# Adding the query and key bias inside the matmul accumulation, and transposing out of PSUM

## The edit

The add of the bias on VectorE (line 1019) goes, and VectorE transposes the queries and keys from their PSUM bank. The bias enters the bank by one more matmul per tile, of 64 contraction rows and 512 columns, ahead of the three passes: two of the 64 rows of its weights are ones, and the rows beside them hold the bias rounded to fp32r and the remainder. GpSimd builds these two operands once, ahead of its first residual; the first query matmul waits for them, a later one for the transpose of the tile before.

```diff
--- before.py
+++ after.py
@@ -182,6 +182,9 @@
         ssum = sb("ssum", [P, NH])
         Ebd = sb("Ebd", [P, NH, BT, S])
         bv_all = sb("bv_all", [P, DC, P])
+        bias_qk = sb("bias_qk", [2 * S, 2 * D], F32R)
+        bias_from = sb("bias_from", [2 * S, P], F32R)
+        one_row = sb("one_row", [2 * S, P])
         AT = sb("AT", [P, DC, P])
 
         X2 = sb("X2", [P, D])
@@ -294,12 +297,13 @@
         wh_ready = sem("wh_ready")
         wl_ready = sem("wl_ready")
         qkv_done = sem("qkv_done")
-        qk_ready = sem("qk_ready")
         qkt_ready = sem("qkt_ready")
         qbd_ready = sem("qbd_ready")
         v_ready = sem("v_ready")
         vp_ready = sem("vp_ready")
         bv_ready = sem("bv_ready")
+        bias_step = sem("bias_step")
+        bias_ready = sem("bias_ready")
         bo_ready = sem("bo_ready")
         s_done = sem("s_done")
         mx_ready = sem("mx_ready")
@@ -540,6 +544,16 @@
                                         f32c("own").rearrange("p (b s) -> p b s", b=BT).unsqueeze(1).broadcast_to([P, NP, BT, S]),
                                         ALU.mult).then_inc(qbd_ready, 1)
 
+            nc.gpsimd.memset(one_row[:, :], 0.0).then_inc(bias_step, 1)
+            pool.wait_ge(bias_step, 1)
+            for r in range(2):
+                nc.gpsimd.memset(one_row[r * S:r * S + 1, :], 1.0).then_inc(bias_step, 1)
+            pool.wait_ge(bias_step, 3)
+            nc.gpsimd.tensor_copy(bias_from[:, :], one_row[:, :]).then_inc(bias_ready, 1)
+            nc.gpsimd.tensor_copy(bias_qk[:, :], row("bqk")[0:2 * S, :]).then_inc(bias_step, 1)
+            pool.wait_ge(bias_step, 4)
+            nc.gpsimd.tensor_tensor(bias_qk[S:2 * S, :], row("bqk")[S:2 * S, :], bias_qk[S:2 * S, :].bitcast(F32), ALU.subtract).then_inc(bias_ready, 1)
+            pool.wait_ge(bias_ready, 2)
             pool.wait_ge(bo_ready, 1)
             residual(0)
 
@@ -1014,13 +1028,9 @@
             def queries(t):
 
                 if later(t, 1):
-                    dve.wait_ge(qkt_ready, t)
+                    dve.wait_ge(qbd_ready, t)
                 dve.wait_ge(qkv_done, t + 1)
-                nc.vector.tensor_tensor(QK[:, :], bank[2][:, :], row("bqk"), ALU.add).then_inc(qk_ready, 1)
-                if later(t, 1):
-                    dve.wait_ge(qbd_ready, t)
-                dve.wait_ge(qk_ready, t + 1)
-                nc.vector.transpose(QKT[:, :, :, :].rearrange("p a b c -> p (a b c)"), QK[:, :]).then_inc(qkt_ready, 1)
+                nc.vector.transpose(QKT[:, :, :, :].rearrange("p a b c -> p (a b c)"), bank[2][:, :]).then_inc(qkt_ready, 1)
 
             def scores(t):
 
@@ -1357,16 +1367,20 @@
                 last.then_inc(xat_done, 1)
 
             def qkv(t):
+                if later(t, 1):
+                    pe.wait_ge(qkt_ready, t)
+                else:
+                    pe.wait_ge(bias_ready, 2)
+                nc.tensor.matmul(bank[2][:, :], bias_from[:, :], bias_qk[:, :], start=True, stop=False)
                 pe.wait_ge(xt_ready, t + 1)
                 if later(t, 1):
-                    pe.wait_ge(qk_ready, t)
                     pe.wait_ge(v_ready, t)
                 passes = [(x, w, c) for x, w in ((XTh, wh_qkv), (XTh, wl_qkv), (XTl, wh_qkv)) for c in range(DC)]
                 for to, part in ((bank[2][:, :], slice(0, 2 * D)), (bank[3][:, 0:D], slice(2 * D, 3 * D))):
                     for k, (x, w, c) in enumerate(passes):
                         if k == 2 * DC:
                             pe.wait_ge(xtl_ready, t + 1)
-                        last = nc.tensor.matmul(to, x[:, c, :], w[:, c, part], start=k == 0, stop=k == len(passes) - 1)
+                        last = nc.tensor.matmul(to, x[:, c, :], w[:, c, part], start=k == 0 and part.start > 0, stop=k == len(passes) - 1)
                 last.then_inc(qkv_done, 1)
 
             def scores(t):
```

## The program it belongs to

```python
xn = x * jax.lax.rsqrt(jnp.mean(x * x, axis=-1, keepdims=True) + EPS) * norm_w
q = (xn @ Wq.T + bq).reshape(B, T, H, hd).transpose(0, 2, 1, 3)
k = (xn @ Wk.T + bk).reshape(B, T, H, hd).transpose(0, 2, 1, 3)
v = (xn @ Wv.T + bv).reshape(B, T, H, hd).transpose(0, 2, 1, 3)
scores = jnp.einsum('bhqd,bhkd->bhqk', q, k) * scale
...
attn = jax.nn.softmax(scores, axis=-1)
out = jnp.einsum('bhqk,bhkd->bhqd', attn, v)
out = out.transpose(0, 2, 1, 3).reshape(B, T, D)
out = out @ Wo.T + bo
return xn + out
```

## Baseline

| what | value |
|---|---|
| time, median of 3 runs | 373.55 us (372.53 to 374.79) |
| the profiled execution's own time | 372.67 us |
| its span in the trace | 370.9 us |
| busy share PE, DVE, ACT, POOL | 75%, 69%, 54%, 70% |
| chain that ended last, by engine | PE 38%, DVE 27%, ACT 12%, issue 11%, POOL 4% |
| POOL L537, 128x512 elements | 16 times, 1039 ns each |
| POOL L539, 128x1024 elements | 16 times, 2382 ns each |
| PE L1369 (queries, keys, values) | 128 of its matmuls on XTh, mean 358 ns |

### One profiled run, no edit

The page is one execution under the profiler, slowest core; times in us unless marked ns, Lnnn a source line. Parts: engine busy times, 40 slices in busy tenths (PEclk is TensorE's granted clock), DMA queues, the critical chain, the costliest instruction groups (busy, mean ns, idle before and its releaser), DMA issues.

```text
span 370.9 us, 8216 instructions
## 1 busy us (share of the span) xinstructions
PE 279.7 (75%) x2609; PEld 239.6 (65%) x2609; DVE 255.2 (69%) x676; ACT 199.2 (54%) x411; POOL 259.2 (70%) x213
## 2 busy tenths in 40 slices
PE   0557697659998998999771112599999998999991
PEld 0334465547877877877550000599999898999991
DVE  4996557997888888888628777654756748474530
ACT  0566436246778788777624000345947458475650
POOL 6995359797878878876007950334989898988753
PEclk9988699998999999999855555569999989899998
DMA  8990000710100100101116130114272655725222
GB/s 250 389 351 0 1 0 3 295 47 2 57 28 28 57 28 28 57 28 41 47 59 226 57 113 0 31 28 143 30 255 36 249 131 171 263 33 198 30 28 28
DMA packets 24646, 35.65 MB, mean 96 GB/s; under 512 B 2097, under 2 KB 19249, under 8 KB 24497
## 3 DMA queue, kind: packets, MB, share of 16 engines
q1 hardware_dynamic: 21552, 31.19, 23.9%
q0 software_dynamic: 3072, 4.20, 6.7%
HBM read 29.09 MB, written 6.29 MB: 95 GB/s over the span
## 4 chain that ended last, share of the span: by engine, by line
PE 38%; DVE 27%; ACT 12%; issue 11%; POOL 4%; DMA 2%; DVEq 1%; ACTq 1%; SPq 0%; POOLq 0%
PE bank L1527 12%; PE bank L1519 9%; ACT Ebd L722 7%; PE bank L1474 4%; PE bank L1298 3%; DVE CTX L1122 3%; DVE X L1044 2%; DVE X L1048 2%; ACT XA L688 2%; ACT X L713 2%; PE bank L1306 1%; PE bank L1403 1%; DMA X<-in_x 1%; PE bank L1289 1%; DVE RES L921 1%
## 5 line engine op out<-in xcount | busy, mean ns | idle before, releaser
L722 ACT ACTIVATE Ebd<-X 32x512 f32<-32x512 f32 x64 | 40.1, 627 | 7.2 <-DVE X L1048 6.6
L584 POOL TENSOR_TENSOR W2l<-V,W2h 128x1024 fp32r<-128x1024 f32 x16 | 42.3, 2650 | 0.9 <-ACT W2h L786 0.9
L614 POOL DMA_INDIRECT out<-CTX,IDX x16 | 33.2, 2077 | 13.3 <-DVE CTX L1248 11.2
L1519 PE MATMUL bank<-XETf,CTX 128*128 128x256 f32 x128 | 39.6, 392 | 0.0
L1519 PE MATMUL bank<-rounded,W1h 128*128 128x256 f32 x128 | 38.7, 384 | 0.0
L1527 PE MATMUL bank<-W2h,rounded 128*128 128x256 f32 x128 | 38.2, 299 | 0.5 <-POOL W2l L584 0.5
L539 POOL TENSOR_TENSOR X<-X,cf 128x1024 f32<-128x1024 f32 x16 | 38.1, 2382 | 0.0
L1527 PE MATMUL bank<-W2h,HMl 128*128 128x256 f32 x128 | 37.5, 293 | 0.0
L1527 PE MATMUL bank<-W2l,rounded 128*128 128x256 f32 x128 | 37.4, 292 | 0.0
L1234 DVE TENSOR_TENSOR HMl<-bank,rounded 128x512 fp32r<-128x512 f32 x32 | 21.8, 690 | 16.1 <-ACT rounded L797 15.4
L786 ACT ACTIVATE W2h<-V 128x1024 fp32r<-128x1024 f32 x16 | 16.8, 1057 | 28.9 <-PE bank L1527 23.6
(11 more groups left out here) (198 smaller groups left out, 841.6 us busy)
## 6 DMA issues: line engine op xcount, KB each, us to landing
CTX<-in_w SPq DMA_DIRECT2D x16, 512.0 KB, 6.4
V<-in_w SPq DMA_DIRECT2D x8, 1024.0 KB, 5.6
CTX<-in_ctx SPq DMA_DIRECT2D x4, 1024.0 KB, 11.5
X<-in_x SPq DMA_DIRECT2D x4, 512.0 KB, 6.4
out<-X SPq DMA_DIRECT2D x16, 128.0 KB, 1.7
x<-X SPq DMA_DIRECT2D x16, 128.0 KB, 1.8
CTX<-in_b SPq DMA_DIRECT2D x1, 1024.0 KB, 8.7
V<-in_w_qkv SPq DMA_DIRECT2D x1, 768.0 KB, 12.9
```

The source lines that it names most:

```text
L584: nc.gpsimd.tensor_tensor(W2l[:, f, :], W2[:, j, f, :], W2h[:, f, :].bitcast(F32), ALU.subtract).then_inc(w2l_ready, 1)
L614: nc.gpsimd.indirect_dma_start(out[:, :], bass.IndirectOffsetOnAxis(ap=IDX[:, e, h:h + 1], axis=0), Y[:, j, h, :], None, compute_op=ALU.ad ...
L722: last = nc.scalar.activation(Ebd[own, :, b, :], ST[own, :, :], ACT.Copy)
L1519: last = nc.tensor.matmul(bank[f // 2][:, (f % 2) * CAP:(f % 2 + 1) * CAP], w[:, f * P:(f + 1) * P], x, start=k == 0, stop=k == len(passes ...
```

## Expected

It took a ring through ScalarE and VectorE to set the steady 6.95 us period; +0.8 us (steady tiles) and +0.5 us (start) summed to +1.3 us, 374.9 us, range 372.0 to 377.0.

## On the chip

Change in run time: +1.6%.

The changed kernel takes 378.42 us (377.96 to 380.02, five runs) against 373.55 us before (372.10 to 375.54): a ratio of 1.0155, 95% interval 1.0119 to 1.0191. By these two medians it is 4.9 us slower; by the ratio it is about 5.8 us, and against the 372.69 us of the 31 runs of the kernel before that were taken with the experiments, it is 5.7 us. Its median lies beyond the 377.0 us at which the range ended.

A forecast was written before the change was run, and what follows sets the result against it.

The forecast's parts named there:

- the chance of a loss over half a per cent: Whole kernel: the slower case, given 0.32, against 0.52 for within half a per cent and 0.16 for faster.
- The add on VectorE is not on the ring: Steady tiles: the bias add follows VectorE's transpose, outside the period-setting ring; removing its 0.65 us mostly lengthens VectorE's later 0.72 us wait.
- The added matmul costs 0.29 us and pushes the values back by as much: TensorE, steady tiles: four 512-column matmuls take 1.18 us, one more about 0.29 us, with nothing idle ahead to absorb it.
- The ring through the values: Steady tiles: second ring, Ebd copies, values product, queries and keys, ScalarE's values copy, Ebd copies; claimed 0.24 us to spare.
- the ring through VectorE: Steady tiles: Ebd copies, next normalised tile, exponentials, VectorE's sum, division and transpose; said to set the 6.95 us period.
- its small growth: Steady tiles: period grows by about 0.05 to 0.1 us, +0.6 to +1.0 us over some 11 tiles.
- The build of about 2.5 us costs 0.5 us at the start: Attention start: GpSimd's build delays the first queries 1 us, the dropped add returns 0.65 us; net about +0.5 us.
- GpSimd's residuals and first spread slip: Attention start: GpSimd's work behind the operand build comes later, part of the about +0.5 us there.
- The last tiles gain a few tenths: Last attention tiles: a gain of a few tenths of a us.

## Afterwards

### Why the prediction was wrong

The prediction was 374.9 us, +1.3 us, with the chance of a loss over half a per cent at 0.32; the kernel took 378.42 us, 4.9 us more by the medians and 5.8 us by the ratio.

**Main cause.** The bias matmul has 64 contraction rows and stands between matmuls of 128, and TensorE's weight loads stop on both sides of it: from the weight load of the transposes ahead of it to the next weights behind the queries, keys and values it took 2.88 us, 2.28 before the change. With the same matmul widened to 128 rows, the further rows of its weights zero, that was 2.52 us, the period (the time from one tile to the next) fell from 7.19 to 6.87 us, and the kernel took 372.68 us against 372.69 for the kernel before it all (ratio 0.9994, 0.9962 to 1.0027; the change as made has 1.0155). That one edit takes away 5.56 of the 5.84 us that attention had become longer: 3.26 in the ten steady tiles, 0.64 behind them, and 1.66 in a stretch near the start that ran at a lower clock. The Trainium skill, "TensorEngine Tiling (Array Packing)", section "Tiling Modes", says that changing the tiling mode drains TensorE; the trace fits it, with 0.17 and 0.24 us idle in the weight loads around the 64-row matmul and none around the 128-row one. That the 64 rows cost this is shown; that a change of mode is the reason is not, as no run separates it from other effects of the shape.

**Second cause.** GpSimd needs 3.0 us to build the operands, right ahead of its first residual. Built in an idle stretch some 24 us earlier, with the 64 rows kept, the kernel took 375.23 us (ratio 1.0053, 1.0022 to 1.0085), and the stage to the fourth values copy was 3.03 us shorter: 1.76 us of it ahead of the first product with the values, 1.27 us behind it. The two causes share part of their cost there: the changed kernel ran the stretch after the first product with the values for 6.7 us at a granted clock of 0.53, against 5.0 us at 0.66 before. Either edit alone shortens that stretch to 5.1 to 5.4 us at 0.68 to 0.70, so the parts don't add. What makes the clock stay low for longer was not isolated: each kernel has one trace, and with 128 rows the stretch ahead of it was the same as in the changed kernel (TensorE busy for 3.0 of 6.7 us). With both edits the kernel took 371.19 us, ratio 0.9946 (0.9918 to 0.9974): the idea itself gains, its two operands as laid out cost.

Step by step:

- *The add on VectorE is not on the ring (the round of steps from one tile's copies to the weight tile Ebd to the next tile's) that sets the steady period.* Right. With no bias of any kind the ten steady tiles took 70.08 us against 69.09, so dropping the add did not shorten them. That it would leave the ring alone was not right: GpSimd and VectorE met at other moments, and the softmax division, which is on the ring, took 906 ns in the mean instead of 759. The period follows the division: 0.69 us with 6.87 (128 rows), 0.77 with 6.95 (before), 1.00 with 7.2 (no bias, every other tile). In the six traces each of the 34 divisions that took over 0.7 us began while a GpSimd operation ran, and ended 0.54 to 0.56 us after it. The Trainium skill, "SBUF — State Buffer", section "SBUF: two separate sides", has a VectorE operation with two SBUF inputs and a GpSimd operation that reads SBUF exclude each other on a shared port pair, the later one waiting for the earlier; these traces agree, though no run varied it alone.
- *The added matmul costs 0.29 us and pushes the values back by as much.* This step failed, and it is the main one. The size was taken from 128-row matmuls in a stream (1.18 us for four) and put on a 64-row one that breaks the stream: 0.60 us, twice as much. At 128 rows it measured 0.24 us, a little under the 0.29.
- *The ring through the values (copies to the weight tile Ebd, product with the values, queries, keys and values of the next tile, copy of those values by ScalarE, copies to Ebd again) has 0.24 us to spare.* The right ring, and it sets the period after the change, but its slack was mis-sized, the other way. The idle time in front of the copies to Ebd leaves out that ScalarE can start them 0.28 us after the start of a values copy of 0.38 us; before, they started 0.62 us after it (136.96 to 137.58 us), so 0.34 us was spare. With 0.60 us more the ring's 6.95 - 0.34 = 6.61 us become 7.21, and 7.19 to 7.20 was measured; with the 0.24 us of 128 rows they become 6.85, under the 6.87 of the ring through VectorE, and the period did not grow. The forecast's own 0.29 us would have fitted into the slack too, so its small growth came from two wrong sizes. Ten tiles became 2.85 us longer, where 0.5 to 1.0 us for ten was forecast.
- *The build of about 2.5 us costs 0.5 us at the start.* Failed in size: 3.0 us of build, the first queries 1.63 us later, and 2.71 us lost by the fourth values copy, 1.05 of it by the first product with the values and 1.66 in the low-clock stretch behind it. That GpSimd's residuals and first spread slip was named, but not that the next tile's normalisation waits for the first residual operation (ScalarE's second normalisation came 4.46 us after the first, before 1.60), nor that the low-clock stretch that was already in the trace of before could grow.
- *The last tiles gain a few tenths.* Behind the last values copy 0.14 us was gained, but the two periods ahead of it took 0.42 us more: from the fourteenth values copy on the stage took 35.61 us, before 35.33.

### What to carry to other kernels

Price an added matmul by its shape among its neighbours, not by its columns alone: 64 contraction rows between matmuls of 128 cost 0.36 us a tile more than 128 here, and the build of the wider operands took the same 3.0 us. Read the slack of a wait from start to start: the idle time in front of an instruction (0.24 us here) is less than the slack (0.34 us) where an engine starts it before the one ahead has ended. Taking an operation off an engine also moves the ones behind it: the division became longer or shorter with the GpSimd operation it met. One-time preparation belongs where its engine is idle: the same 3.0 us were hidden some 24 us earlier, and in front of the first residual they cost 1.8 us directly and 1.3 us more in the low-clock stretch behind.

### What the runs showed of the hardware

- A 64-row matmul of 512 columns between 128-row ones lengthened TensorE's work on a tile by 0.60 us, the same columns with 128 rows by 0.24 us.
- VectorE's 32x32 transpose of 512 columns takes 0.67 to 0.72 us from PSUM and 0.71 us from SBUF.
- The same division on VectorE (128x512, two operands in SBUF) took from 0.69 us to 1.94 us; when a GpSimd operation was running at its start and it became longer, it ended 0.54 to 0.56 us after that operation. The longest began while GpSimd ran a 1024-wide multiplication (start of attention in the changed kernel, timeline; the multiplication ends at 81.63 us, the division at 82.17):

```profile
79.26 2.37 POOL L543 TENSOR_TENSOR X<-X,cf 128x1024 f32<-128x1024 f32 x1
...
80.25 1.92 DVE L1054 TENSOR_TENSOR X<-X,ssum 128x512 f32<-128x512 f32 x1
```
